# Patch embedding: ScalarE's weight loads begin after the third tile's patches, and four products of zeros run first

**Profile.** How to read it: one execution, slowest core, us unless ns; L and a number is a source line. 1 busy time by engine, 2 the same in 40 slices (tenths; PEclk the granted TensorE clock), 3 DMA queues, 4 the chain that set the end, 5 groups by cost and what they waited for, 6 DMA issues and landing times.

```text
span 1306.3 us, 23677 instructions
## 1 busy us (share of the span) xinstructions
PE 1199.4 (92%) x7582; PEld 973.9 (75%) x7582; DVE 752.3 (58%) x1655; ACT 623.5 (48%) x1018; POOL 509.5 (39%) x384
## 2 busy tenths in 40 slices
PE   6989997899988999999889999999899999999980
PEld 5977886566664788788787888888677777777760
DVE  1883553466666475577726432223577777777755
ACT  0125553565563555444544222222566666666643
POOL 0453443554431435233013577100355555654530
PEclk9988999899998999999989999999999999999995
DMA  9490000000000200000000454422533333333326
GB/s 306 169 282 14 1 1 1 1 2 2 0 1 2 89 1 1 1 2 1 1 1 13 164 193 165 93 86 69 161 52 52 54 53 51 53 53 54 51 28 196
DMA packets 68787, 82.16 MB, mean 63 GB/s; under 512 B 17088, under 2 KB 62944, under 8 KB 65632
## 3 DMA queue, kind: packets, MB, share of 16 engines
q1 hardware_dynamic: 51600, 63.34, 15.8%
q0 software_dynamic: 14624, 14.36, 7.4%
q10 hardware_dynamic: 2480, 3.30, 0.9%
HBM read 52.46 MB, written 28.51 MB: 62 GB/s over the span
## 4 chain that ended last, share of the span: by engine, by line
PE 56%; DMA 7%; issue 6%; DVE 6%; ACT 4%; POOL 1%; DVEq 0%; ACTq 0%; POOLq 0%; SPq 0%
PE PS L1099 10%; PE PS L1190 7%; DMA acc_rows<-mem 6%; PE PS L1110 6%; PE PS L1174 4%; PE PS L741 4%; PE PS L753 3%; PE PS L1163 2%; PE PS L1164 2%; PE PS L1167 2%; PE PS L1183 2%; PE PS L756 2%; PE PS L804 1%; PE PS L794 1%; ACT mem L1319 1%
## 5 line engine op out<-in xcount | busy, mean ns | idle before, releaser
L2302 POOL DMA_INDIRECT acc_rows<-mem x79 | 186.4, 2360 | 265.4 <-DMA acc_rows<-mem 152.8
L1099 PE MATMUL PS<-rows_split,shared_split 128*128 128x512 f32 x640 | 162.2, 402 | 0.0
L1989 DVE TENSOR_TENSOR ex_weights<-mem,ex_weights 128x1536 fp32r<-128x1536 f32 x79 | 138.9, 1758 | 30.5 <-ACT ex_weights L1472 30.5
L1652 DVE TENSOR_TENSOR ff_inner<-mem,ff_inner 128x512 fp32r<-128x512 f32 x96 | 78.8, 821 | 112.7 <-ACT ff_inner L1284 112.4
L1099 PEld LDWEIGHTS PS<-rows_split,shared_split 128*128 128x128 f32 x640 | 118.4, 188 | 21.6
L741 PE MATMUL PS<-x_split,ff_split 128*128 128x512 f32 x480 | 129.2, 401 | 2.2 <-issue 2.2
L1190 PE MATMUL PS<-mem 128*128 x632 | 123.8, 339 | 0.8 <-ACT mem L1514 0.8
L1472 ACT CAST ex_weights<-mem 128x1536 fp32r x79 | 116.8, 1479 | 14.8 <-issue 4.5
L1190 PEld LDWEIGHTS PS<-mem 128*128 128x128 f32 x632 | 100.5, 189 | 29.9 <-issue 29.9
L1281 ACT ACTIVATE mem<-PS,mem 128x512 f32<-128x512 f32 x96 | 66.2, 689 | 95.9 <-PE PS L741 94.8
L741 PEld LDWEIGHTS PS<-x_split,ff_split 128*128 128x128 f32 x480 | 91.2, 190 | 24.9 <-issue 3.2
(11 more groups left out here) (314 smaller groups left out, 2480.6 us busy)
## 6 DMA issues: line engine op xcount, KB each, us to landing
mem<-in_experts SPq DMA_DIRECT2D x16, 1152.0 KB, 9.5
mem<-in_patches SPq DMA_DIRECT2D x7, 1536.0 KB, 8.0
sorted_rows<-mem SPq DMA_DIRECT2D x1, 7742.0 KB, 30.9
mem<-sorted_rows SPq DMA_DIRECT2D x79, 96.0 KB, 1.9
mem<-acc_rows SPq DMA_DIRECT2D x8, 384.0 KB, 7.2
out_dram<-mem SPq DMA_DIRECT2D x8, 384.0 KB, 2.6
acc_rows<-mem SPq DMA_DIRECT2D x7, 384.0 KB, 3.6
mem<-sorted_rows SPq DMA_DIRECT2D x79, 32.0 KB, 1.8
```

The lines of the kernel that those rows point to most:

```text
L1099: mm = pe.matmul(PS[:, 2 + 2 * (m % 2) + g, :], shs[:, w, g, P * m:P * m + P], sx[:, b, x, :], start=i == 0, stop=i == 4)
L1652: dve.tensor_tensor(inner[:, 1, :], s["hid"][:, n % 2, :], plain(inner[:, 0, :]), ALU.subtract)\
L1989: dve.tensor_tensor(ew[b][:, 1, :], mem[:, bass.ds(w, 3 * MI)], plain(ew[b][:, 0, :]), ALU.subtract)\
L2302: pool.indirect_dma_start(ACC, bass.IndirectOffsetOnAxis(ap=tokidx[:, b:b + 1], axis=0), ey[:, b, :], None, compute_op=ALU.add).then_inc(e ...
```

**Timings so far.**

| what | value |
|---|---|
| time, median of 3 runs | 1310.49 us (1309.3 to 1311.13) |
| profiled execution, its own time | 1308.12 us |
| its span | 1306.3 us |
| TensorE products busy | 1199.4 us (92%) |
| VectorE, ScalarE, GpSimd busy | 752.3, 623.5, 509.5 us |
| mean granted TensorE clock | 0.967 |
| ScalarE's queue of loads (q10) | 2480 packets, 3.30 MB |
| TensorE busy in the first three stretches of 10 us | 1.08, 9.76, 8.07 us |
| moved in the first four stretches of 10 us | 249, 343, 322, 163 GB/s |

**Computes.**

```python
xp = input.reshape(B, C, H // P, P, W // P, P)
x = jnp.einsum('bchpwq,dcpq->bhwd', xp, patch_w) + patch_b
x = x.reshape(B, -1, D)
x = _layernorm(x, ln_g, ln_b)
x = x + _sinusoidal_pe(N, D)
...
a = jax.nn.sigmoid(alpha)
```

**Change tried.** The name `late_in` counts the constants' loads, `patch_in[0]` the tiles 0, 2, 4 and 6. ScalarE now first waits for the constants and makes the exponential of alpha; its 18 weight loads wait for tile 2 instead of tile 0. GpSimd sets 512 columns of a buffer to zero that the embedding writes later, and TensorE, ahead of its wait for the patch weights, makes four products from it into a PSUM bank that is written anew before its use.

```diff
-        em_chain = sem("embed_chain")
+        em_chain, warm_set = sem("embed_chain"), sem("warm_rows_set")
+        WARM = 4
...
+            pe.wait_ge(warm_set, 1)
+            for n in range(WARM):
+                pe.matmul(PS[:, 7, :], XT[:, 0, 0:P], XT[:, 0, 0:TT], start=True, stop=True)
             pe.wait_ge(patch_w_in, 16)
...
-            act.wait_ge(patch_in[0], 16)
+            act.wait_ge(late_in, 64)
+            act.activation(mix[:, 0:1], alpha, ACT.Exp, scale=-1.0).then_inc(exp_alpha, 1)
+            act.wait_ge(patch_in[0], 32)
             for dst, name in ((wff1, "ff1_w"), (wff2, "ff2_w"), (wqkv, "qkv_w"), (wproj, "proj_w"),
...
-            act.wait_ge(late_in, 64)
-            act.activation(mix[:, 0:1], alpha, ACT.Exp, scale=-1.0).then_inc(exp_alpha, 1)
...
+            pool.memset(XT[:, 0, 0:TT], 0.0).then_inc(warm_set, 1)
             pool.wait_ge(late_in, 64)
```

**Effect.** About level: a run takes 0.46% less time than it did.

| | before | after |
|---|---|---|
| time, median of 7 runs each | 1310.44 us (1308.98 to 1311.13) | 1303.36 us (1301.31 to 1308.09) |
| ratio of the times | | 0.9954, 95% interval 0.9936 to 0.9971 |
| profiled execution, its own time | 1308.12 us | 1307.29 us |
| its span | 1306.3 us | 1305.5 us |
| TensorE products busy | 1199.4 us | 1204.3 us |

The kernel is faster by 0.46% (0.29 to 0.64%): 6.1 us by the means, which the ratio compares, and about 7 us by the medians. The seven times after are not of one kind: five lie from 1301.31 to 1303.63 us, two at 1307.29 and 1308.09 us, and the trace is of one of those two. It must be read as that of a poor execution; a second trace follows with the experiments.

The account below looks back on a forecast made before the run. TensorE, waiting for patches, bounds the first 42 us: 5.6 us removed, less tile 3's new wait and possible clock loss, leaves 0.6 to 2.4; zeros add about 1. Together some 2.5 us: 1308.0 us, range 1305.2 to 1310.4.

Parts of the forecast that it names:

- TensorE waits for patches in the first 42 us: Start of the kernel: TensorE sets the pace, waiting 0.79 us before tile 1 and 3.04 us before tile 2.
- what it gains by tile 4 moves everything behind it: Later, VectorE waits for TensorE again at tile 4, so TensorE's gain by then moves everything behind it; no separate size.
- The waits before tiles 1 and 2 and tile 2's slow start go: Tiles 1 and 2, cleared of ScalarE's loads: 0.8 + 3.0 + 1.75 = 5.6 us taken away.
- The exponential, sooner, keeps VectorE from holding tile 2: At tile 2: the exponential, at 27.2 us before, comes earlier, so VectorE's reads will not hold tile 2; no separate size.
- The loads only move: At tile 3: patches land at 39.7 us, TensorE waits nearly 3 us, may lose 1.75; 0.6 to 2.4 us left.
- The zeros have less than an even chance: Before tile 0: zeros end several microseconds before 8.9 us; keeping the clock adds 2 to 3 us, about 1 on average.
- A slower kernel at 1313 us: At tile 3: load burst holds patches past 44 us, TensorE waits 7 us, restarts slowly; 1313 us; chance of slower 0.05.

**Why the prediction was wrong.**

The main cause is ScalarE's weight loads, 3.30 MB on a queue of their own. Started at 10.9 us, they shared the DMA engines with the patches of tiles 1 and 2, on which TensorE waits: tile 2's patches took 11.6 us to land beside them and 6.8 us without them. With these loads (and the exponential that they had kept back) moved, and no zeros, the kernel took 1304.77 us where the kernel before took 1309.11 us beside it, a ratio of 0.9962 (0.9946 to 0.9978); the whole change had 0.9954 (0.9936 to 0.9971). The exponential alone gave 0.9988 (0.9976 to 1.0), the zeros alone 0.9995 (0.9979 to 1.0011). No run moved the loads and left the exponential behind them.

The prediction was 1308.0 us (1305.2 to 1310.4), a gain of 2.5 us; measured were 1303.36 us, a gain of about 7. Point by point:

- *TensorE waits for patches in the first 42 us, and what it gains by tile 4 moves everything behind it.* Right. In eight traces the feed-forward starts 51.8 to 51.9 us after tile 4's products, whenever these start (44.53 to 52.41 us).
- *The waits before tiles 1 and 2 and tile 2's slow start go.* Right: after the change the first three tiles' 144 products run on without a wait, and tile 2's patches land in 6.8 us instead of 11.6. The 5.6 us (0.79 and 3.04 of wait, 1.75 of slow start) allowed for it came from one execution of 1308.1 us, 2.3 us under the median. In the two kernels with the loads left early that had the zeros alone or the exponential alone added, tile 2 waited 4.96 and 4.14 us and its products took 10.57 and 11.01 us. That the kernel before is like this when it takes 1310 us is likely, but neither of its two traces shows it.
- *The exponential, sooner, keeps VectorE from holding tile 2.* It was not what held tile 2, and alone it brings no gain that is clear of noise: with it alone moved, VectorE started at 20.11 us instead of 29.54 and tile 2 still waited until 32.01 us for its patches. That it must not stay behind the moved loads is likely, as VectorE awaits it, but not shown.
- *The loads only move: tile 3 now shares with them, waits nearly 3 us and may lose 1.75 us of clock again, so 0.6 to 2.4 us are left.* This is the step that failed, in its size: by tile 4 the gain is 2.87 us without the zeros and 3.66 us with them (tile 4 at 47.88 and 47.09 us for 50.75), where 0.6 to 2.4 us were forecast, the zeros not counted. The restart was allowed up to 1.75 us and cost 0.10 in both (8.07 us for 7.97); the wait was put at nearly 3 us, from a landing of 11.9 us, and was 2.77 and 1.70, from landings of 11.2 and 10.2. The sharing itself is right: tile 3's patches took 11.8 us to land for 8.2 before, and with the loads put off by one more tile they took 6.3 and tile 3 did not wait. But the slow restart was weighed as if it would come again, and in the traces of two commoner executions it does not: with the changed kernel at 1304.42 us tile 3 waited 1.70 us and its products took 8.07, and without the zeros it waited 2.77 us and they took 8.07 too. Only the execution of 1307.29 us did what was forecast, and worse: 3.32 us of wait and 10.84 us of products, and there the gain by tile 4 was 0.17 us. This step does not account for the whole miss: 3.66 us by tile 4 is 1.2 us over the 2.5 forecast in all, and the rest of the measured 6 to 7 us is in no trace (see below).
- *The zeros have less than an even chance, about 1 us on average.* The size holds by luck, as the way does not: the forecast was an average over no gain and 2 to 3 us, and neither came. They do not end well ahead of the first patches: TensorE begins them at 5.0 us and ends them near 11.4, after the patches of tile 0 are there (where there are no zeros its products start at 8.67 to 9.97 us). Then tile 0 runs at full speed. With the loads moved, the three tiles' products take 23.56 us with the zeros and 25.81 without, and end at 34.6 to 34.8 us instead of 35.5, some 0.8 us sooner. Between the whole change and the loads alone the times do not decide (0.9954 and 0.9962, with intervals that overlap).
- *A slower kernel at 1313 us, if tile 3 waited until 44 us.* The wait came, to 37.3, 39.0 and, without the zeros, 39.1 us, not to 44.

What stays open: the traces account for 3.5 to 3.7 us between the kernel before (1308.1 and 1308.2 us) and a common execution of the changed one (tile 4 at 47.09 us for 50.6 to 50.75), while the medians differ by 5 to 7. The rest lies in executions that were not traced: those of the kernel before at 1310 us and over, those of the changed kernel at 1300 to 1302 us, and the two of the kernel with the zeros alone at 1302.29 and 1302.77 us. Over a whole execution the mean granted clock was 0.962 to 0.963 in the three slowest of the kernel before (1313.24 to 1313.62 us), 0.970 to 0.971 in the three fastest of the changed one (1300.16 to 1301.31 us), and 0.970 and 0.969 in those two with the zeros. The clock goes along with the time, but where in the execution it was lost is not shown.

**What to carry to other kernels.**

Loads for a later stage that start beside the transfers the present stage waits for can cost that stage time even from a queue of their own, as here; start them later, and look which transfer they sit beside then. Moving them does not take the contention away: it pays where the new neighbour has slack, and a short wait (here 1.70 and 2.77 us) cost only itself and not a slow restart of TensorE as well. Take the terms of a forecast from an execution near the median, or say how far the traced one lies from it.

**What the runs showed of the hardware.**

The patches of a tile, 1536 KB, took 6.3 to 7.2 us from issue to landing for tiles 2 to 6 with at most the very last of ScalarE's loads beside them, 8.1 to 10.0 us for tile 3 beside the last part of loads that had started at tile 0's landing, and 9.7 to 13.1 us for tiles 2 to 5 in the thick of the loads, though the two are on different queues. Other neighbours count as well: tile 1's patches, issued right behind the constants, took 10.2 to 11.2 us without ScalarE's loads and 11.6 to 13.5 us with them. The Trainium skill, "DMA: Bandwidth & Descriptors", section "Queues, rings and completion order", says that an engine takes turns between the queues that have work for it; the longer landings agree, the turns themselves are in no trace here.

TensorE's slow restart did not follow the length of the wait in order. Behind waits of 1.70 and 2.77 us a tile's products took 8.07 us, behind 3.04 us 9.72, behind 3.32 us 10.84, behind 4.14 us 11.01, behind 4.27 us 9.64 and behind 4.96 us 10.57, where 7.97 is the time without a wait. The granted clock tells the same: in the stretch from 30 to 40 us it was 1.00 with the waits of 1.70 and 2.77 us, and 0.66 to 0.89 with the longer ones. Between the two traced executions of the changed kernel, 1304.42 and 1307.29 us, the products of tile 3 differ by 2.77 us, nearly the whole 2.87 us.

The clock's record was of no use in the first 20 us: it gives 1.00 there before and after, while the first tile's products took 10.83 us in the kernel before and later ones 7.97. The eight recorded products of zeros took 6.44 us, 0.80 us each; by the columns alone they would have taken 0.44 us at the pace of the products behind them (23.56 us for 144 of 192 columns), which is an estimate. There the durations have to be read instead.
